# State-space scan and ternary MLP: own half prepared with tokens on partitions, in two PSUM banks, before the leading steps; 16 decay factors in the two others

### Which function is being tuned?

```python
# x: (4, 1024, 512); u = layernorm(x); every product below is per sequence
x_dbl = einsum('bld,ed->ble', u, W_xproj)            # 64 + 16 + 16 columns
dlt, Bm, Cm = x_dbl[..., :64], x_dbl[..., 64:80], x_dbl[..., 80:]
delta = softplus(einsum('blr,dr->bld', dlt, W_dt) + b_dt)
A = -exp(A_log)                                      # (512, 16)
# for each token:  h = exp(delta * A) * h + delta * B * u ;  y = sum_n h * C
y = scan(...) + u * D_param
x = x + y
# then x = x + ffn(layernorm(x)):
w_hat = sign(round(w / (mean|w| + eps))) * mean|w|   # both weights, ternary
h = gelu(quantised(layernorm(x)) @ w_hat_fc.T)
out = quantised(layernorm(h)) @ w_hat_proj.T
```

### What does the change do?

The own half is transposed (`own_ut`) and projected (`make_dc`) before the leading steps, in place of most of the filler transposes. Its delta is made with tokens on partitions in banks 0 and 1 of `y`, one pair of token tiles after the other; delta times u is taken there directly, so that delta and not the product is transposed back (`own_delta`). Banks 2 and 3 of `y` hold the decay factors of the 16 direct steps, which are spread over the steps. VectorE no longer multiplies u by D (L1214): the matmul that begins the sum in `y` takes a diagonal matrix of D in place of the identity. The dictionary of places changes throughout.

```diff
-    WARM_UP, WARM_DELTA, WARM_FFN = 30, 52, 26
+    WARM_UP, WARM_UT, WARM_FFN = 30, 14, 26
-    POOL_STEPS = [4, 5, 6, 7, 8, 10, 11, 12, 16, 17, 18, 22, 25, 33, 42, 47]
+    POOL_STEPS = [3, 5, 7, 9, 12, 15, 19, 22, 25, 28, 32, 36, 42, 45, 50, 56]
-    OWN_BY_DVE = ('ln',)
     AT = dict(
...
-        abs1=0, abs3=7, round0=55, round1=56, round2=58, round3=61, sign1=56, sign0=62, sign2=62, sign3=62,
-        corr0=31, corr1=35, du0=44, du1=51, ln0=39, ln1=45,
+        abs1=4, abs2=6, abs3=9, round0=26, round1=34, round2=40, round3=46, sign0=32, sign1=41, sign2=46, sign3=54,
+        corr0=14, corr1=32, ln0=21, ln1=38, du0=23, du1=40,
...
+        work = [work_lead[:, :], bs[:, 1]]
+        corr = [delta[:, OWN]..., bs[:, 2]]
+        ln_out = [pp[:, :, :]..., bs[:, 1]]
+        diag_d = spare[:, 0:D]
...
         def lead_dut_bank(a):
-            return y[:, a % (ND - 1)]
+            return y[:, 2 - a % 2]
+        def decay_bank(k):
+            return y[:, 2 + k % 2]
...
+# GpSimd
+                def skip_diagonal():
+                    ...
+                    nc.gpsimd.tensor_tensor(diag_d..., ident (broadcast), dpar (broadcast), ALU.mult)
                 def du(c, g):
+                    # own half
+                        nc.gpsimd.tensor_tensor(dut[:, c, ...], delta_part(c, g), u_norm[c][:, span(c, g)], ALU.mult)
...
+# ScalarE
+                def evac_delta(p):
+                    act.wait_ge(dt_full, 2 * p + 2)
+                    nc.scalar.activation(delta[:, OWN, 2 * p:2 * p + 2], y[:, 0:2], ACT.Copy).then_inc(dt_ready, 1)
+                def decay_direct(k, a, n, source):
+                    if k >= 2:
+                        act.wait_ge(step_done, step_of_direct[k - 2] + 1)
+                    else:
+                        act.wait_ge(dsum_ready, ND)
+                        act.wait_ge(dut_ready, ND - 1)
+                    nc.scalar.activation(decay_bank(k), source, ACT.Exp, scale=neg_a[:, a, n:n + 1]).then_inc(exp_ready, 1)
-                for g in range(ND):
-                    log_z(LEAD, g)
-                magnitudes(ABS_BY_ACT[0])
+                evac_ut(OWN, 0)
+                log_z(LEAD, 0)
+                log_z(LEAD, 1)
+                evac_ut(OWN, 1)
+                log_z(LEAD, 2)
+                log_z(LEAD, 3)
...
+# TensorE
-                nc.tensor.matmul(..., wdt[:, a * P:(a + 1) * P], dc[:, :])          # z of the own half
+                nc.tensor.matmul(y[:, a % 2], dc[:, a * P:(a + 1) * P], wdt[:, :], start=True, stop=True)
-                def own_dut(p):
...
+                def own_delta(a):
+                    pe.wait_ge(delta_ready, ND + PAIRS)
+                    if a >= 2:
+                        pe.wait_ge(dt_ready, 1)
+                    for t in range(NT):
+                        i = nc.tensor.transpose(y[:, a % 2, t * P:(t + 1) * P], delta[:, LEAD, t, a * P:(a + 1) * P], ident[:, :])
                 def skip():
-                                                 ident[:, :], is_transpose=True, start=(a == 0), stop=False,
+                                                 diag_d[:, a * P:(a + 1) * P], start=(a == 0), stop=False,
-                keep_warm(y[:, ND - 2], WARM_DELTA)
+                own_ut(0)
+                own_ut(1)
+                keep_warm(y[:, 2], WARM_UT)
+                own_ut(2)
+                own_ut(3)
+                for a in range(ND):
+                    make_dc(OWN, a)
                 lead_dut(0)
                 lead_dut(1)
...
-                pe.wait_ge(gam_ready, 1)
-                pe.wait_ge(dut_ready, ND + PAIRS)
+                pe.wait_ge(dt_ready, PAIRS)
+                pe.wait_ge(step_done, step_of_direct[-1] + 1)
                 skip()
...
+# VectorE
-                            j = nc.vector.tensor_scalar(ut[:, OWN, q], ut[:, OWN, q], dpar[:, q:q + 1], None, ALU.mult)
...
-                    nc.vector.scalar_tensor_tensor(da[:, i % DA], da[:, i % DA], 1.0, pp[:, k % 4] if pool_turn else fill[bank_of(k)],
+                    nc.vector.scalar_tensor_tensor(da[:, i % DA], decay_bank(k) if pool_turn else da[:, i % DA], 1.0, pp[:, k % 4] if pool_turn else fill[bank_of(k)],
```

More of the change, by code:

```diff
@@ L97, in build @@
     ABS_AT = (0, SPLIT // 2, SPLIT - 2, SPLIT)
-    OWN_BY_DVE = ('ln',)
     AT = dict(
[L102 to L106, removed]
-        abs1=0, abs3=7, round0=55, round1=56, round2=58, round3=61, sign1=56, sign0=62, sign2=62, sign3=62,
-        corr0=31, corr1=35, du0=44, du1=51, ln0=39, ln1=45,
+        pe_bt=5, pe_z0=7, pe_z1=8, pe_gamma=22, pe_z2=25, pe_z3=26, pe_delta0=44, pe_delta1=44, pe_delta2=49, pe_delta3=49,
+        dve_r0=13, dve_z0=18, dve_gamma=24, dve_r1=30, dve_z1=36,
+        act_lead_dut0=0, act_lead_dut1=0, act_lead_dut2=2, act_lead_dut3=3, act_dc=3, act_bt=7,
+        act_z0=10, act_e0=11, act_ln0=19, act_z1=29, act_e1=30, act_ln1=36, act_delta0=47, act_delta1=52,
+        abs1=4, abs2=6, abs3=9, round0=26, round1=34, round2=40, round3=46, sign0=32, sign1=41, sign2=46, sign3=54,
+        corr0=14, corr1=32, ln0=21, ln1=38, du0=23, du1=40,
     )
@@ L150, in build @@
         work_lead = sb("work_lead", [P, NT * D])
-        work = [work_lead[:, :], xl[:, :, :].rearrange("p t d -> p (t d)")]
+        u_norm = [work_lead[:, :], xl[:, :, :].rearrange("p t d -> p (t d)")]
         ut = sb("ut", [P, 2, ND, CH])
@@ L175, in build @@
         spare = sb("spare", [P, F])
+        work = [work_lead[:, :], bs[:, 1]]
+        corr = [delta[:, OWN].rearrange("p a t -> p (a t)"), bs[:, 2]]
+        ln_out = [pp[:, :, :].rearrange("p r t -> p (r t)"), bs[:, 1]]
+        diag_d = spare[:, 0:D]
         raw = [cb[:, k, :] for k in range(CG)]
-        raw += [work_lead[:, :], dsum[:, :, :].rearrange("p a t -> p (a t)")[:, 0:F], work[OWN], spare[:, :]]
+        raw += [work_lead[:, :], dsum[:, :, :].rearrange("p a t -> p (a t)")[:, 0:F], u_norm[OWN], spare[:, :]]
         b_wide = hh
@@ L232, in build @@
         tern_act = sem("tern_act")
-        ud_ready = sem("ud_ready")
+        dd_ready = sem("dd_ready")
+        dt_full = sem("dt_full")
+        dt_ready = sem("dt_ready")
         skip_done = sem("skip_done")
@@ L289, in z_bank, with delta_part @@
                 return fill[g]
-            return y[:, channels(c, g)].rearrange("p a t -> p (a t)")
+            return y[:, 0:2].rearrange("p t d -> p (t d)")
+        def delta_part(c, g):
+            return delta[:, LEAD, channels(c, g)].rearrange("p a t -> p (a t)")
         def round_weights(pool, k, values):
@@ L412, in _ @@
                 sp.wait_ge(exp_ready, STEPS)
-                sp.wait_ge(dut_full, ND + PAIRS)
+                sp.wait_ge(du_ready, ND + PAIRS)
                 for k in range(CG, WP):
+                    if k == WP - 1:
+                        sp.wait_ge(skip_done, 1)
                     sp.dma_start(raw[k], w_pieces[k]).then_inc(raw_in[k], 16)
@@ L452, in correction @@
                                             ALU.subtract).then_inc(corr_ready, 1)
[L454 to L458, removed]
                 def du(c, g):
                     pool.wait_ge(delta_ready, after(c, g))
-                    nc.gpsimd.tensor_tensor(work[c][:, span(c, g)], delta[:, c, channels(c, g)].rearrange("p a t -> p (a t)"),
-                                            ut[:, c, channels(c, g)].rearrange("p a t -> p (a t)"), ALU.mult).then_inc(du_ready, 1)
+                    if c == LEAD:
+                        nc.gpsimd.tensor_tensor(work[c][:, span(c, g)], delta_part(c, g),
+                                                ut[:, c, channels(c, g)].rearrange("p a t -> p (a t)"), ALU.mult).then_inc(du_ready, 1)
+                    else:
+                        nc.gpsimd.tensor_tensor(dut[:, c, channels(c, g)].rearrange("p t d -> p (t d)"), delta_part(c, g),
+                                                u_norm[c][:, span(c, g)], ALU.mult).then_inc(du_ready, 1)
+                def skip_diagonal():
+                    pool.wait_ge(w_in, 4 * 16)
+                    pool.wait_ge(id_ready, 5)
+                    nc.gpsimd.tensor_tensor(diag_d.rearrange("p (a k) -> p a k", a=ND), ident[:, :].unsqueeze(1).to_broadcast([P, ND, P]),
+                                            dpar[:, :].unsqueeze(2).to_broadcast([P, ND, P]), ALU.mult).then_inc(dd_ready, 1)
                 def diagonal(c, j, n):
@@ L488, in _ @@
                     rstd(k)
-                pool.wait_ge(id_ready, 5)
+                skip_diagonal()
                 diagonal(LEAD, 0, LEAD_DIAG[0])
@@ L500, in _ @@
                     for p in range(PAIRS):
-                        if "corr" not in OWN_BY_DVE and i == AT[f"corr{p}"]:
+                        if i == AT[f"corr{p}"]:
                             correction(OWN, p)
-                        if "ln" not in OWN_BY_DVE and i == AT[f"ln{p}"]:
-                            add_ln(OWN, p)
-                        if "du" not in OWN_BY_DVE and i == AT[f"du{p}"]:
+                        if i == AT[f"du{p}"]:
```

(108 more changed lines are left out.)

9 lines of the change are left out of this document (3 added, 6 removed).

### What did one profiled run look like?

How to read it: one execution, slowest core, us unless ns; L and a number is a source line. 1 busy time by engine, 2 the same in 40 slices (tenths; PEclk the granted TensorE clock), 3 DMA queues, 4 the chain that set the end, 5 groups by cost and what they waited for, 6 DMA issues and landing times. The chain is left out here.

```text
span 263.2 us, 4528 instructions; the slowest of 8 cores (261.7 to 263.2 us)
## 1 busy us (share of the span) xinstructions
PE 226.8 (86%) x1560; PEld 175.3 (67%) x1560; DVE 234.2 (89%) x367; ACT 193.7 (74%) x312; POOL 173.5 (66%) x189
## 2 busy tenths in 40 slices
PE   5789699677995869779898898988999998899995
PEld 5538586467885769669687796975754444555574
DVE  3679999999999997999999999999999799879431
ACT  1159599798984669999897988989707899895210
POOL 4214999987969950599989999888387884040100
PEclk9999999999999959999999999999999999999999
DMA  7889500000000009999300000000000000000202
GB/s 166 258 296 292 164 0 9 0 0 1 2 1 0 2 0 228 291 296 326 139 0 4 0 2 0 0 2 1 4 0 0 0 2 1 0 0 0 82 13 69
DMA packets 4672, 17.47 MB, mean 66 GB/s; under 512 B 1237, under 2 KB 1493, under 8 KB 2986
## 3 DMA queue, kind: packets, MB, share of 16 engines
q1 hardware_dynamic: 4650, 17.18, 21.7%
HBM read 16.09 MB, written 1.09 MB: 65 GB/s over the span
## 5 line engine op out<-in xcount | busy, mean ns | idle before, releaser
L526 POOL TENSOR_TENSOR pp<-hh,cb 128x512 f32<-128x512 f32 (+1 forms) x62 | 73.6, 1217 | 21.1 <-DVE hh L1250 19.8
L635 ACT ACTIVATE w<-dsum,neg_a 128x512 f32<-128x512 f32 x64 | 42.2, 713 | 13.8 <-DVE w L1224 13.0
L901 PE MATMUL y<-ident,pp 128*128 128x128 f32 x256 | 42.0, 282 | 10.4 <-POOL pp L526 6.6
L635 ACT ACTIVATE w<-delta,neg_a 128x512 f32<-128x512 f32 x64 | 44.9, 713 | 7.2 <-DVE hh L1250 7.0
L874 PE MATMUL dbu<-dg,dut 128*128 128x128 f32 x256 | 35.5, 288 | 10.6 <-DVE w L1224 8.6
L1250 DVE TENSOR_TENSOR_SCAN hh<-w,hst,aux 128x512 f32<-128x512 f32 (+1 forms) x40 | 42.8, 1099 | 0.8 <-POOL pp L526 0.5
L874 PEld LDWEIGHTS dbu<-dg,dut 128*128 128x128 f32 x256 | 32.4, 200 | 14.2 <-issue 7.6
L901 PEld LDWEIGHTS y<-ident,pp 128*128 128x128 f32 x256 | 27.9, 141 | 20.2 <-POOL pp L526 17.7
L1250 DVE TENSOR_TENSOR_SCAN hh<-w,hst,dbu 128x512 f32<-128x512 f32 (+1 forms) x32 | 36.8, 1189 | 0.2 <-PE dbu L882 0.2
L874 PE MATMUL aux<-dg,dut 128*128 128x128 f32 x256 | 33.9, 281 | 1.3 <-DVE w L1224 1.3
L644 ACT ACTIVATE bs<-dut,bt 128x512 f32<-128x512 f32 x48 | 33.8, 709 | 0.0
(11 more groups left out here) (178 smaller groups left out, 403.2 us busy)
## 6 DMA issues: line engine op xcount, KB each, us to landing
cb<-in_w_pieces SPq DMA_DIRECT2D x4, 1024.0 KB, 10.0
cb<-c_dram SPq DMA_DIRECT2D x4, 1024.0 KB, 11.6
xl<-in_x_lead SPq DMA_DIRECT2D x4, 256.0 KB, 4.1
xo<-in_x_own SPq DMA_DIRECT2D x2, 512.0 KB, 8.8
hh<-b_dram SPq DMA_DIRECT2D x1, 1024.0 KB, 8.3
work_lead<-in_w_pieces SPq DMA_DIRECT2D x1, 1024.0 KB, 13.8
dsum<-in_w_pieces SPq DMA_DIRECT2D x1, 1024.0 KB, 16.9
xl<-in_w_pieces SPq DMA_DIRECT2D x1, 1024.0 KB, 19.1
```

The lines of the kernel that those rows point to most:

```text
L526: nc.gpsimd.tensor_tensor(pp[:, r % 4, lo:hi], hh[:, r % 4, lo:hi], cb[:, n // per, n % per * CH + lo:n % per * CH + hi], ALU.mult).then_i ...
L635: nc.scalar.activation(da[:, g % DA], source, ACT.Exp, scale=neg_a[:, a, n:n + 1]).then_inc(exp_ready, 1)
L901: i = nc.tensor.matmul(y[:, t, a * P:(a + 1) * P], pp[:, r % 4, t * P:(t + 1) * P], ident[:, :], is_transpose=True, start=False, stop=(s = ...
```

### How fast was the old version?

| | before |
|---|---|
| time, median of 3 | 265.45 us (265.36 to 274.66) |
| the profiled execution's own time | 264.97 us |
| its span (slowest core; all cores 261.7 to 263.2) | 263.2 us |
| PE busy, whole span | 226.8 us (86%) |
| DVE busy, whole span | 234.2 us (89%) |
| ACT busy, whole span | 193.7 us (74%) |
| POOL busy, whole span | 173.5 us (66%) |
| busy from 35 to 100 us: PE, DVE, ACT, POOL | 53.1, 64.1, 51.6, 53.2 us of 65 |
| granted TensorE clock | 1.00 in every stretch but 90 to 100 us, 0.66 there |

### What was expected?

VectorE was taken to bound the leading steps; 10.6 us (direct steps), 6.0 (D), about 1 (waits) and 1 (logarithm) made 18.5 us, less 3 to 5 for waiting and perhaps 1 for the projection: 13.5 off, 252.0 us, range 247.5 to 258.0.

### What happened to the run time?

Run time went up by 2.0%.

The changed kernel takes 270.99 us (median of 4 runs, 270.28 to 271.46) against 265.61 us, a ratio of 1.0202 with a 95% interval of 1.0177 to 1.0226: it is slower by about 2.0%. The changed kernel wasn't run again beside the experiments; the kernel before was, and its three medians are this close.

A forecast was written before the change was run, and what follows sets the result against it.

The forecast's parts named there:

- VectorE is full and sets the pace: Leading steps, 35.9 to 106.7 us: VectorE almost without a gap, so work taken off it leaves the time unless another engine takes over.
- The 16 direct steps: VectorE's leading steps: with the decay in PSUM about 680 ns each instead of 1,338, saving 10.6 us.
- The multiplication by D gone: VectorE in the leading stage: its four multiplications by D disappear, saving 6.0 us.
- The additions of the logarithm: Leading stage on VectorE: the additions of the logarithm save another 1 us.
- TensorE's skip matmuls stay as many: TensorE, alongside the removed multiplications by D: the number of its skip matmuls does not change.
- The 1.5 us of waits on TensorE: VectorE's waits on TensorE, 1.5 us in the kernel before: about 1 us of them goes.
- Three nearly full engines that wait for each other: Leading stage: VectorE about 53, ScalarE 57, GpSimd about 51 us; waiting for each other in order loses some 3 to 5 us.
- The projection put ahead of the leading steps: Ahead of the first leading product: the own projection may delay it by about 1 us, against the magnitudes moved off that place.
- The strongest way to no gain: Leading stage: ScalarE becomes the bound, decays queued behind its waits, losing some 14 us; time about 266 us; within 2%: 0.08.

### Why was the prediction wrong?

The forecast was 252.0 us (247.5 to 258.0), faster; measured were 270.99 us, slower by 2.0% (interval 1.8 to 2.3%).

**Main cause.** The instructions that prepare the own half stand at places in the in-order queues to which their partner engine hasn't got yet, and everything behind them waits too. In the stage of the leading steps VectorE waits 19.8 us on the slowest core (15.5 to 19.8 us over the cores), where it waited 1.6 us before (0.2 to 2.0 us), which is more than the work taken off it (its busy time in the stage fell from 69.0 to 58.5 us). With the same instructions, banks and buffers and only the places moved, VectorE's waits fell to 7.5 to 9.1 us on the cores that kept a mean granted clock above 0.94, and the median span of such cores from 266.9 to 258.0 us, below the 262.4 us of the kernel before. With only four places of GpSimd moved it was 263.3 us, so these four make 3.6 of the 8.9 us.

**How it comes about.** GpSimd's correction of the own half's softplus stood at step 31 before; now it stands at step 14. At 41 us GpSimd had reached it, but VectorE made its input only at 50.6 us, so GpSimd stood 9.6 us, and the diagonal matrices and direct products behind it were late. TensorE waited 12.9 us for the matrices in three pieces of some 4 us. The spread of the direct steps lets GpSimd get there sooner, but isn't the fault: with the old list put back alone the 9.6 us fell to 4.3, and the median span rose by 4.9 us. With the corrections seven and six steps later and the two products six steps later, all of GpSimd's waits before the corrections together fell from 11.7 to 1.0 us. GpSimd wasn't the only one. TensorE had stood before that, 2.4 us for a copy by ScalarE, and VectorE 2.15 us behind it; moving the own half's first projection from step 7 to 9 was part of moving all places.

Behind each of the three waits for matrices TensorE ran at a lower granted clock (16 matmuls in 3.45, 3.67 and 3.78 us against 1.95). By the Trainium skill, "TensorE: Matmul & The Clock Gate", section "HAM oscillation — how this bites in real kernels", waits for DMA between bursts of matmuls make the clock fall back, so that the next burst starts at the lower level. The trace shows the same behind waits for GpSimd, with a mean granted clock of 0.71 from 90 to 100 us after a wait of 4.45 us. With the group at 93.35 us (3.12 us) this is 6.2 us more of TensorE's time than at the full clock, worked out from these four durations and 1.95. How much of it reached the span wasn't measured.

**The terms, one by one.**

- *VectorE is full and sets the pace, so what leaves it leaves the time.* True of the kernel before, and the prediction allowed for another engine taking over, but hardly for the queues. Putting the decay factors of the direct steps back from PSUM into SBUF added 9.9 us of VectorE work and 3.45 us of span in the changed kernel, and 7.1 us of work and 6.75 us of span once the places were moved.
- *The 16 direct steps (those whose input term GpSimd makes) at about 680 ns instead of 1,338, 10.6 us.* Right as busy time: 688 ns, 9.9 us less. By the Trainium skill, "SBUF — State Buffer", section "Who interferes with whom", a VectorE instruction with two SBUF inputs contends with a GpSimd one that reads SBUF. The runs agree: 688 ns with the decay in PSUM, 1,308 ns with only that put back into SBUF.
- *The multiplication by D gone, 6.0 us.* Right for VectorE.
- *The additions of the logarithm save 1 us.* Right: 2.4 us in two instructions, against 3.3 us before.
- *"TensorE's skip matmuls stay as many."* Wrong. These are the products that begin the sum in `y`. As transposes they were 16 instructions in 1.91 us, as true fp32 products they are 32 in 3.74 us, and they stand right before the first input term of the own scans. With transposes back alone the span fell by 1.85 us. The page of the kernel before had the count to see it: 512 matmul instructions for the diagonal products of 64 input terms, four products each, so two instructions to a product.
- *The 1.5 us of waits on TensorE shrink by 1 us.* Wrong: VectorE waited 8.1 us for its input terms, and 3.35 us more ahead of the first own scan.
- *Three nearly full engines that wait for each other lose 3 to 5 us.* This is the step that failed. I added up the busy time of VectorE, ScalarE and GpSimd, 53, 57 and 51 us, and took a round allowance for their order without tracing one hand-over; VectorE alone waited 15.5 to 19.8 us. The busy times came near (58.5, 60.7 and 49.2 us in a stage of 79 us; VectorE's is 5.5 us over, of which 2.3 us are a sum of magnitudes that moved into the stage and 3.0 us slower making of signs, 6.8 instead of 3.8 us; why these slowed wasn't tested). The savings as listed add up to 18.6 us and leave 52.1 of 70.7 us, where the prediction has 18.5 and about 53; this changes nothing. The places were in the diff and could have been set against the lead of each engine: what lets it run ahead, and what it meets first.
- *The projection put ahead of the leading steps may delay them by about 1 us, against the magnitudes moved off that place.* The last instruction ahead of them started 0.3 us later than before (31.83 against 31.52 us), and with a sum of magnitudes of 2.3 us moved behind it the first step came at 34.1 us instead of 35.9.
- *The strongest way to no gain: ScalarE waits in order with the decays queued behind it, 266 us.* The right kind of mechanism, mostly on other engines. ScalarE did stand 18.9 us in the stage, but VectorE waited for its decay factors only 1.2 us; it waited 7.2 us for GpSimd's products and 8.1 us for TensorE's. The prediction gave 0.08 to a time within 2% and 0.04 to slower by more, far too little.

**What stays open.** With all places moved the chip's time was 266.57 us, ratio 1.0044 (1.0020 to 1.0067), not below before, and in each execution four or more cores had a granted clock of about 0.81 through the middle of it; the spans of such cores had a median of 264.2 us. The places explain the spans at the full clock; that better places would make the whole chip faster is not shown. Of the 13.5 us of the forecast the span had 4.4 us then. What VectorE still waited on the fastest core (3.3 us ahead of the first scan of the own half, 2.2 us for ScalarE, 1.7 us for GpSimd) was not taken further.

### What carries over to other kernels?

When work is moved between engines that run in order, a table of busy times says only what is possible. For each hand-over ask how far its consumer can run ahead of its producer (the depth of its rings) and put it that many steps later. The longest wait of a queue shows where to begin, and not where to end: moving GpSimd's four places gave 3.6 of the 8.9 us, and new waits stood elsewhere. Taking work off the busiest engine changes every lead, so all places must be looked at again. And before calling an fp32 product the same as a transpose, count its instructions.

### What did the runs show of the hardware?

- An fp32 product of 128x128 by 128x128 is two matmul instructions, a transpose of the same size one: 32 in 3.74 us against 16 in 1.91 us, so 2:1 in time as well. By the Trainium skill, "TensorE: Matmul & The Clock Gate", section "Terms", the transpose mode is 4 times faster for FP32; this measurement says 1.96 times and decides here.
- Cores of one die had different granted clocks in the same execution: with all places moved cores 0 and 1 had means of 0.99 and 0.98 and cores 2 and 3 of 0.88. On core 5 every stretch from 115 to 175 us had 0.81, between TensorE's two levels of 1.2 and 2.4 GHz, with TensorE busy for 14.8 of the first 15 us of it. How many core spans had a mean clock below 0.94 differed with the kernel on one and the same chip: 56 of 72 with all places moved, none of 96 for the kernel before (the changed kernel had none in its 32). What brings it about was not tested.
